# Deeper block rings, four half-steps of one-hots, and the second sort's offsets added by ScalarE

### Which function is being tuned?

```python
def L0(input, heads, tails, rel, W_self, b_self, W_rel, b_rel):
    h_self = input @ W_self.T + b_self
    H_all = jnp.einsum('rod,nd->rno', W_rel, input) + b_rel[:, None, :]   # 16 relations
    msg_to_heads, msg_to_tails = H_all[rel, tails], H_all[rel + R, heads]
    agg = segment_sum(msg_to_heads, heads, N) + segment_sum(msg_to_tails, tails, N)
    return relu(h_self + agg)

def gcn_conv(x, W, b, src, dst, w):          # used twice in L1, then rows are normalised
    h = x @ W
    deg = segment_sum(w, dst, N)
    dinv = where(deg > 0, rsqrt(deg), 0)
    return segment_sum(h[src] * (dinv[src] * w * dinv[dst])[:, None], dst, N) + b

x = layernorm(x + L0(x, src, dst, edge_type, ...))
x = layernorm(x + L1(x, edge_index, edge_weight, ...))
```

### What was edited?

The rings of source one-hots and weighted one-hots grow from 16 to 32 places, that of block sums from 6 to 12; weighted one-hots are made 8 chunks ahead instead of 4. The three rings move to another region of SBUF. The edge one-hots get four half-steps of four chunks instead of two, and both engines that make them run two half-steps ahead instead of one. In the second sort TensorE no longer adds the offsets of the eight groups to the positions with an identity matmul; ScalarE adds them, one activation per group with the offset as bias, while it copies the positions out of PSUM into one of two SBUF buffers, from which VectorE's predicated copy reads. TensorE's next tile of positions waits for ScalarE's copy instead of VectorE's.

```diff
--- before.py
+++ after.py
@@ -60,9 +60,9 @@
 KX = KT // 2
 KI = 1024
 DUMPS = 16
-KRING = 16
-ARING = 6
-EARLIER = 4
+KRING = 32
+ARING = 12
+EARLIER = 8
 LATER = 2
 SCANS = 5
 SCAN = TILES // SCANS
@@ -70,6 +70,7 @@
 SLOTS = 8
 HALF = SLOTS // 2
 HALVES = CH // HALF
+HELD = 4
 
 BANKS = 4
 EARLY = 2
@@ -241,14 +242,15 @@
         records = flat_g[:, 0:2 * COLS].rearrange("p (j w) -> p j w", w=2)
 
         with ExitStack() as over:
-            onehot = over.enter_context(nc.sbuf_tensor("onehot", [P, 1024], F32R))[:, :].rearrange("p (h k f) -> p h k f", h=2, k=HALF)
+            onehot = over.enter_context(nc.sbuf_tensor("onehot", [P, HELD * HALF * P], F32R))[:, :].rearrange("p (h k f) -> p h k f", h=HELD, k=HALF)
         rings = sb("rings", [P, 1024 + 3 * NR * P + 4 * P])
         bias_raw = rings[:, 0:2 * D].rearrange("p (b f) -> p b f", b=2)
         bias_b = bias_raw
         second = rings[:, 1024:]
-        hotS = region_r[:, 0:KRING * P].rearrange("p (b f) -> p b f", b=KRING)
-        hotW = second[:, 0:KRING * P].rearrange("p (b f) -> p b f", b=KRING)
-        accA = second[:, KRING * P:(KRING + ARING) * P].rearrange("p (b f) -> p b f", b=ARING)
+        hotS = region_b[:, 0:KRING * P].rearrange("p (b f) -> p b f", b=KRING)
+        hotW = region_b[:, KRING * P:2 * KRING * P].rearrange("p (b f) -> p b f", b=KRING)
+        accA = region_b[:, 2 * KRING * P:(2 * KRING + ARING) * P].rearrange("p (b f) -> p b f", b=ARING)
+        place_c = second[:, D * 2:D * 2 + 2 * CH].rearrange("p (b j) -> p b j", b=2)
         grouped = second[:, 3 * NR * P:3 * NR * P + 4 * P].rearrange("p (b f) -> p b f", b=2)
         pos0, work0, work1, place = [second[:, i * CC[0]:(i + 1) * CC[0]] for i in range(4)]
         place_i = place.bitcast(I32)
@@ -633,11 +635,45 @@
                                                     ACT.Copy, scale=v[:, j:j + 1])
                 last.then_inc(s_plane, 1)
 
+            apart = [0]
+
+            def equal(into, values, done):
+
+                for i in range(HALF):
+                    nc.scalar.activation(into[:, i, :], lane[:, :], ACT.Abs, scale=-1.0,
+                                         bias=values[:, i:i + 1]).then_inc(s_apart, 1)
+                apart[0] += HALF
+                act.wait_ge(s_apart, apart[0])
+                nc.scalar.activation(into, into, ACT.Relu, scale=-1.0, bias=one[:, 0:1]).then_inc(done, 1)
+
+            def hots(step):
+                h = step - HALVES
+                if step == HALVES:
+                    act.wait_ge(s_lists[1], 1)
+                act.wait_ge(s_prod, (step - HELD + 1) * HALF)
+                equal(onehot[:, step % HELD], lane1[:, h * HALF:(h + 1) * HALF], s_hot1)
+
+            def placed_again(t):
+
+                act.wait_ge(s_pos, TILES + t + 1)
+                if t >= 2:
+                    act.wait_ge(s_ext, TILES + t - 1)
+                for g in range(NG):
+                    at = (g % 4) * GC
+                    last = nc.scalar.activation(place_c[:, t % 2, g * GC:(g + 1) * GC], psum[6 + g // 4][:, at:at + GC],
+                                                ACT.Identity, bias=sm[:, 8, t, g:g + 1])
+                last.then_inc(s_moved, 1)
+
             carried = 0
             for h in range(HALVES):
+                for c in range(h * HALF, (h + 1) * HALF):
+                    if PLACE_AT <= c < PLACE_AT + 2 * TILES and (c - PLACE_AT) % 2 == 0:
+                        placed_again((c - PLACE_AT) // 2)
                 while carried * RC < routed((h + 1) * HALF + AHEAD_ROUTES):
                     carry(carried)
                     carried += 1
+                if h >= HALVES - 2:
+                    hots(h + 2)
                 act.wait_ge(s_prod, (h + 1) * HALF)
                 parts = ps_deg[h % 2][:, 0:2 * HALF].rearrange("p (k w) -> p w k", w=2)
                 nc.scalar.copy(degpart[:, h * HALF:(h + 1) * HALF], parts[:, 0, :]).then_inc(s_dcol, 1)
@@ -656,22 +692,6 @@
                         act.wait_ge(s_sum, i + 1)
                         nc.scalar.copy(kept.rearrange("p (x k) -> p x k", x=2), halves).then_inc(s_sumc, 1)
 
-            def equal(into, values, done):
-
-                for i in range(HALF):
-                    nc.scalar.activation(into[:, i, :], lane[:, :], ACT.Abs, scale=-1.0,
-                                         bias=values[:, i:i + 1]).then_inc(s_apart, 1)
-                apart[0] += HALF
-                act.wait_ge(s_apart, apart[0])
-                nc.scalar.activation(into, into, ACT.Relu, scale=-1.0, bias=one[:, 0:1]).then_inc(done, 1)
-
-            def hots(step):
-                h = step - HALVES
-                if step == HALVES:
-                    act.wait_ge(s_lists[1], 1)
-                act.wait_ge(s_prod, (step - 1) * HALF)
-                equal(onehot[:, step % 2], lane1[:, h * HALF:(h + 1) * HALF], s_hot1)
-
             def hot_sources(q):
                 k = q * HALF
                 if q == 0:
@@ -681,10 +701,10 @@
                 at = k % KRING
                 equal(hotS[:, at:at + HALF, :], laneK[:, k:k + HALF], s_hotS)
 
-            apart, sources = [0], [0]
-            for step in range(HALVES - 1, 2 * HALVES):
-                if step + 1 < 2 * HALVES:
-                    hots(step + 1)
+            sources = [0]
+            for step in range(HALVES, 2 * HALVES):
+                if step + 2 < 2 * HALVES:
+                    hots(step + 2)
                 if step == PICKED_AT:
                     act.wait_ge(s_picked, 2)
                     nc.scalar.copy(wK.rearrange("p (x k) -> p x k", x=2), halves).then_inc(s_pickc, 1)
@@ -1118,10 +1138,10 @@
                     link(nc.vector.memset(posf, -1.0))
                 if PLACE_AT < c <= PLACE_AT + 2 * TILES and (c - PLACE_AT) % 2:
                     t = (c - PLACE_AT) // 2
-                    dve.wait_ge(s_pos, TILES + t + 1)
+                    dve.wait_ge(s_moved, TILES + t + 1)
                     nc.vector.copy_predicated(posf.rearrange("p (h j) -> p h j", h=2),
                                               oh[:, t, :].bitcast(I16).rearrange("p (h j) -> p h j", h=2),
-                                              ps[:, 6:8, 0:CH // 2]).then_inc(s_ext, 1)
+                                              place_c[:, t % 2, :].rearrange("p (h j) -> p h j", h=2)).then_inc(s_ext, 1)
                     dve.wait_ge(s_ext, TILES + t + 1)
                 if c == ENDED_AT - 1:
                     link(nc.vector.tensor_scalar(kb[:, 11, :], sm20[:, 0, 2, :], -1.0, None, ALU.add))
@@ -1189,9 +1209,9 @@
                 n, h = divmod(step, HALVES)
                 which = lane_of[n][:, h * HALF:(h + 1) * HALF].unsqueeze(2).to_broadcast([P, HALF, P])
                 lanes = lane[:, :].unsqueeze(1).to_broadcast([P, HALF, P])
-                if step >= 2:
-                    dve.wait_ge(s_prod, (step - 1) * HALF)
-                nc.vector.tensor_tensor(onehot[:, step % 2], lanes, which, ALU.is_equal).then_inc(s_hot, 1)
+                if step >= HELD:
+                    dve.wait_ge(s_prod, (step - HELD + 1) * HALF)
+                nc.vector.tensor_tensor(onehot[:, step % HELD], lanes, which, ALU.is_equal).then_inc(s_hot, 1)
 
             def hot_blocks(c):
                 for k in range(incidences(c), incidences(c + 1)):
@@ -1229,9 +1249,10 @@
             nc.vector.tensor_tensor(pair_r[:, :, 1], w0, pair_r[:, :, 0].bitcast(F32), ALU.subtract).then_inc(s_pairl, 1)
             dve.wait_ge(s_hev, GEMMS)
             hots(0)
+            hots(1)
             for c in range(2 * CH):
-                if c % HALF == 0 and c // HALF + 1 < HALVES:
-                    hots(c // HALF + 1)
+                if c % HALF == 0 and c // HALF + 2 < HALVES:
+                    hots(c // HALF + 2)
                 hot_blocks(c + EARLIER)
                 if c % 2 and c >= 3:
                     add(c // 2 - 1)
@@ -1393,11 +1414,7 @@
                     nc.tensor.matmul(into, notbefore[:, :], onehotT[d][:, t, h * half:(h + 1) * half],
                                      start=True, stop=False)
                     mm = nc.tensor.matmul(into, ones_h[:, :], runcount[d][:, t, h * half:(h + 1) * half],
-                                          start=False, stop=(d == 0))
-                    if d:
-                        mm = nc.tensor.matmul(into.rearrange("p (g c) -> p g c", c=GC), ident[:, :],
-                                              sm[:, 8, t, 4 * h:4 * h + 4].unsqueeze(2).to_broadcast([P, 4, GC]),
-                                              start=False, stop=True)
+                                          start=False, stop=True)
                 mm.then_inc(s_pos, 1)
 
             def first_sort():
@@ -1424,7 +1441,7 @@
                 if PLACE_AT <= c < PLACE_AT + 2 * TILES and (c - PLACE_AT) % 2 == 0:
                     t = (c - PLACE_AT) // 2
                     pe.wait_ge(s_delta, 2)
-                    pe.wait_ge(s_ext, TILES + t)
```

(3 more changed lines are left out.)

### Where does the old version spend its time?

One profiled execution on the slowest core, in us unless ns is written; L12 is line 12 of the kernel. 1 busy time (PEld: TensorE's weight loads), 2 busy tenths in 40 slices (PEclk: granted clock), 3 DMA queues, 4 the chain that ended last, 5 costly groups with the idle time before them and its releaser, 6 DMA issues. The chain is left out here.

```text
span 3396.3 us, 47980 instructions
## 1 busy us (share of the span) xinstructions
PE 3142.9 (93%) x13336; PEld 2084.6 (61%) x13336; DVE 2227.0 (66%) x5045; ACT 1694.3 (50%) x4799; POOL 2013.4 (59%) x1984
## 2 busy tenths in 40 slices
PE   5999999999997989999999889989999999879998
PEld 4888888888863545455554334445545544469987
DVE  7422323232356599889888756898888888765565
ACT  3200000000000079898888117978989888643444
POOL 0677777777637567777777747666666666500000
PEclk9999999999998999999999999999999999989999
DMA  3333333333334556666666658978999889925553
GB/s 143 110 125 117 127 129 116 125 116 128 120 93 142 152 162 185 185 189 187 189 189 183 196 127 245 267 228 256 269 261 264 258 259 262 223 89 185 171 172 114
DMA packets 350224, 599.22 MB, mean 176 GB/s; under 512 B 62952, under 2 KB 196352, under 8 KB 349452
## 3 DMA queue, kind: packets, MB, share of 16 engines
q0 software_dynamic: 127536, 350.62, 36.9%
q1 hardware_dynamic: 221736, 244.85, 22.2%
q10 hardware_dynamic: 692, 0.68, 0.1%
HBM read 436.64 MB, written 159.29 MB: 175 GB/s over the span
## 5 line engine op out<-in xcount | busy, mean ns | idle before, releaser
L564 POOL DMA_INDIRECT region_k<-table,lists x1328 | 1364.2, 1027 | 660.8 <-PE ps L1529 394.8
L1529 PE MATMUL ps<-region_k,onehot 128*128 128x512 f32 x2656 | 1419.5, 625 | 10.4 <-DMA region_k<-table,lists 7.1
L531 POOL DMA_INDIRECT sorted<-region_k,rings x625 | 625.5, 1001 | 284.2 <-issue 189.7
L1539 PEld LDWEIGHTS ps<-rings,region_k 128*128 128x128 f32 x2048 | 301.7, 192 | 444.7 <-issue 417.0
L1380 PE MATMUL ps<-w_hi,x_hi 128*128 128x512 f32 x1360 | 530.9, 390 | 34.3 <-DVE w_lo L793 34.3
L805 DVE TENSOR_TENSOR region_s<-ps,rings 128x512 f32<-128x512 f32 x280 | 193.6, 692 | 543.2 <-PE ps L1382 543.2
L1381 PE MATMUL ps<-w_lo,x_hi 128*128 128x512 f32 x1360 | 530.3, 390 | 0.0
L1382 PE MATMUL ps<-w_hi,x_lo 128*128 128x512 f32 x1360 | 530.2, 390 | 0.0
L1226 DVE TENSOR_TENSOR region_a<-ps,region_a 128x512 f32 x664 | 455.1, 685 | 100.0 <-PE ps L1529 81.6
L1529 PEld LDWEIGHTS ps<-region_k,onehot 128*128 128x128 f32 x2656 | 412.8, 194 | 84.0 <-issue 61.9
L632 ACT ACTIVATE slot_r<-hot_r,pair_r 128x128 fp32r<-128x128 f32 x1328 | 452.8, 390 | 0.0
(11 more groups left out here) (303 smaller groups left out, 3613.1 us busy)
## 6 DMA issues: line engine op xcount, KB each, us to landing
table<-region_s SPq DMA_DIRECT2D x160, 512.0 KB, 2.8
matrix<-rings SPq DMA_DIRECT2D x1024, 64.0 KB
region_b<-matrix SPq DMA_DIRECT2D x80, 640.0 KB, 3.9
region_k<-table,lists POOLq DMA_INDIRECT x1328
sorted<-region_k,rings POOLq DMA_INDIRECT x625, 2.2
region_b<-in_wrelT_dram SPq DMA_DIRECT2D x8, 1024.0 KB
region_k<-in_wrelT_dram SPq DMA_DIRECT2D x8, 1024.0 KB
region_b<-in_xT_dram SPq DMA_DIRECT2D x1, 5000.0 KB, 14.9
```

The source lines that it names most:

```text
L531: pool.indirect_dma_start(sorted0[:, :], bass.IndirectOffsetOnAxis(ap=place_i[:, j:j + 1], axis=0), records[:, j, :], None).then_inc(s_put ...
L564: pool.indirect_dma_start(gathered[:, slot, :], None, tables[n][:, :], bass.IndirectOffsetOnAxis(ap=idx_of[n][:, c - n * CH:c - n * CH + 1 ...
L1529: nc.tensor.matmul(psum[pair % BANKS], hot.bitcast(F32), gathered[:, slot, :], start=(c % 2 == 0), stop=(c % 2 == 1)).then_inc(s_prod, 1)
L1539: nc.tensor.matmul(ps_inc(c, k), hotS[:, k % KRING, :], hotW[:, k % KRING, :], start=True, stop=True).then_inc(s_inc, 1)
```

### How fast was the old version?

| what | number |
|---|---|
| median of 3 runs (lowest to highest) | 3383.41 us (3374.04 to 3386.45) |
| the profiled execution | 3398.06 us, span 3396.3 us |
| TensorE matmul busy | 3142.9 us (93%) |
| VectorE busy | 2227.0 us (66%) |
| ScalarE busy | 1694.3 us (50%) |
| GpSimd busy | 2013.4 us (59%) |
| mean granted clock of TensorE | 0.979 |
| TensorE busy from 1040 to 2970 us | 1769.3 of 1930 us |
| edge loop, first to last edge product | 990.4 to 2970.2 us |
| offsets of the second sort (L1398), first to last | 1086.6 to 1157.4 us |

### What was expected?

TensorE was taken to bound the kernel where the change acts. Terms of about 40 us (second pass), 8 us (first pass) and 12 us (second sort) sum to 60 us, giving 3325 us, between 3290 and 3370.

### Faster or slower?

New time over old: 0.9764, so faster.

The changed kernel takes 3302.3 us (median of 4 runs, 3299.67 to 3312.82) beside 3384.93 us of the kernel before (4 runs): the ratio is 0.9764, with a 95% interval of 0.973 to 0.9799. It is faster by 82.6 us. The profiled span went from 3396.3 to 3311.1 us, with a granted clock of 0.979 and 0.977.

What follows compares the result with a forecast made beforehand.

Steps and rivals of the forecast that it cites:

- three terms: Whole kernel: second pass about 40 us, first pass 8 us, second sort 12 us, together 60 us less.
- The second pass: Edge loop's second pass: deeper rings remove most waits for block writes and block sums, about 40 us less.
- The second sort: Second sort: offset matmuls leave TensorE, ScalarE makes 160 small copies; a tile falls from 3.6 to about 3.0 us, 12 us.
- The first pass: First pass: four half-steps remove VectorE's 77.0 us wait for a free half-step of one-hots; 8 us less.
- That step: First pass: four half-steps end VectorE's wait, so its sums come less late to TensorE; 8 us.
- sign of lost time: First pass: TensorE's weight loads wait 55.5 us for VectorE's late sums; 8 us counted.
- The feared way out: Writes bound by DMA engines, deeper rings only move the wait, and sort tiles stretch; about 3400 us, slower given 0.07.
- Its other half: Second sort: the eight copies and their hand-overs stretch each tile to 5 us, part of the about 3400 us case.

### Why was the prediction right, and where it was not?

**The main cause.** The ring of block sums had six places, and VectorE, which adds up the blocks, had to wait for a write to DRAM to land before it could use a place again. The kernel before with twelve places for block sums and no other part of the change takes 3318.8 instead of 3384.7 us: 65.9 of the 82.6 us that the change brings. With everything changed except that ring, the kernel takes 3365.1 us. Putting the offsets of the second sort on ScalarE brings the rest: with the identity matmuls back on TensorE the changed kernel takes 3321.9 us, 19.6 us more.

The forecast was 3325 us, between 3290 and 3370, and the measured 3302.3 us lies inside; the direction was right. Its sum was 60 us, in three terms, of which two were too small and one brought nothing.

**The second pass: right mechanism, size too small.** The prediction took VectorE's wait for block writes and TensorE's wait for block sums behind it as the cost, and counted 40 us, a little over half of TensorE's 65.2 us, because the DMA engines were 90% busy. TensorE's wait for block sums did fall by 40.0 us, to 25.2 us, but the second pass became 70.9 us shorter. The prediction also said that the change can win TensorE's idle time and the matmuls it removes, hardly more. That missed how the time is recorded: 43.1 us came out of TensorE's idle time and 27.8 us out of its busy time, with the same matmuls. They did not run faster: the median step from one start to the next, 0.43 us behind a matmul of 512 columns and 0.11 us behind one of 128, is the same in both traces. Matmul records overlap and their ends are modelled, so a matmul that starts a little late lengthens the busy time and shows no idle time.

A DMA share of 0.89 did not mean that the engines had nothing more to give: the share went to 0.94, and the rate from 257 to 279 GB/s. The better measure, seen afterwards, was VectorE's own wait. It was busy for 767.9 us and waited 76.6 us for writes, together 844.5 of 887.0 us; being in order, each of these waits held back all the work behind the sum. 64.7 us of the wait went, and the pass became 70.9 us shorter. With twelve places alone it was 65.1 and 71.6 us. Between the whole change and the same with six places it is 60.4 and 63.7 us, while TensorE's wait for sums differs by only 33.4 us.

How the six places ran out can be seen on VectorE's timeline of the kernel before (start, length, engine, line, operation, and in brackets the idle time before it):

```profile
2642.25 0.78 DVE L1210 SCALAR_TENSOR_TENSOR rings<-rings,region_k,ps 128x128 f32<-128x128 f32 x2
...
2643.46 0.78 DVE L1210 SCALAR_TENSOR_TENSOR rings<-rings,region_k,ps 128x128 f32<-128x128 f32 x2
...
2645.01 0.34 DVE L1210 SCALAR_TENSOR_TENSOR rings<-rings,region_k,ps 128x128 f32<-128x128 f32 x1
...
2645.78 0.34 DVE L1210 SCALAR_TENSOR_TENSOR rings<-rings,region_k,ps 128x128 f32<-128x128 f32 x1
2646.47 0.35 DVE L1210 SCALAR_TENSOR_TENSOR rings<-rings,region_k,ps 128x128 f32<-128x128 f32 x1 [0.35 <-DMA matrix<-rings]
...
2647.85 0.78 DVE L1210 SCALAR_TENSOR_TENSOR rings<-rings,region_k,ps 128x128 f32<-128x128 f32 x2
...
2649.20 0.35 DVE L1210 SCALAR_TENSOR_TENSOR rings<-rings,region_k,ps 128x128 f32<-128x128 f32 x1 [0.31 <-DMA matrix<-rings]
```

The sum at 2649.20 needs the place of the sixth sum before it, the second of the pair that starts at 2643.46 and ends at 2644.24: 4.96 us had gone by. The sum at 2646.47 needs the place of the one that began at 2642.25 and took 0.34 us, 3.9 us before. On average a sum came every 887.0 / 1024 = 0.87 us, so six places left 6 x 0.87 - 0.34 = 4.9 us for a write. From the end of a sum to the landing of its write the trace shows 4.05 us at the median and 5.6 us at the 95th percentile (808 of the 1,024 writes, those whose 16 landing marks are all recorded). A usual write thus fitted, but a slow one, or a burst of sums closer than 0.87 us, did not, and VectorE waited 129 times. Twelve places at the new pace of 816.1 / 1024 us leave 9.2 us.

**The second sort: right, a little better than forecast.** The prediction said that eight copies on ScalarE take 2 us per tile, that TensorE waits for them, and that a tile falls from 3.6 to about 3.0 us, 12 us in all. Measured are 16.9 us; a tile went from 3.62 to 2.78 us, from its first matmul of positions to that of the next tile. Groups of the kernel after over the 20 tiles (busy us and mean ns of one, then idle time before):

```profile
L663 ACT ACTIVATE rings<-ps,region_k 128x83 f32<-128x83 f32 x160 | 37.5, 346 | 26.5 <-PE ps L1416 26.5
```

Waits of the same stretch:

```profile
PEld ps L1414 <- issue: 16.8, 19, 0.9
DVE region_k L1142 <- ACT rings L663: 15.1, 20, 1.8
```

The 160 copies keep ScalarE busy for 37.5 us, 1.88 us per tile, on an engine that had been busy for 2.5 of 75.6 us there. TensorE's weight loads do wait for them before the next tile, 16.8 us in all, named "issue" in the trace: in one tile the eight copies ran from 1112.44 to 1114.32 us, and the next weight load for positions began at 1114.43. Most of that wait was hidden, because the edge products in front were still running. The first matmul of positions started 0.71 us after the edge matmul before it, at the median, instead of 0.43 us, which is some 0.28 us per tile or 5.6 us in all. TensorE's busy time went from 75.6 to 56.6 us, which outweighs that. The Trainium skill, in "ScalarE: Activation LUTs", section "What ACT_TABLE_LOAD costs", gives 280 ns plus 0.833 ns per column for an activation with a bias per partition, and 93 ns of overlap between neighbours. By that, 83 columns are an estimated 349 ns, and eight in a row 2.1 us; the trace has 346 ns and 1.88 us, so the single one agrees and the row is somewhat faster.

**The first pass: wrong.** The prediction counted 8 us for the four half-steps, since VectorE waited 77.0 us for room for one-hots and was late with its sums. That step failed. With two half-steps put back, the changed kernel takes 3305.1 us beside 3302.3 us, no difference that the runs can show. VectorE's wait only moved: in the routing stretch it waited 55.3 us for room for one-hots before and 70.9 us for the next product after, because TensorE, busy for 641 of 671 us there, sets the pace. Here an engine's wait for the engine that bounds the stretch was no cost to be won back.

The prediction took the weight loads' wait for sums as a sign of lost time. Waits of the kernel before in the routing stretch:

```profile
DVE onehot L1194 <- PE ps L1529: 55.3, 45, 3.1
...
PEld ps L1528 <- DVE region_a L1226: 30.8, 47, 2.6
PE ps L1528 <- DMA region_k<-table,lists: 25.1, 37, 1.8
...
PE ps L1528 <- DVE region_a L1226: 2.4, 3, 2.0
```

Weight loads overlap matmuls here (347 us of them and 641 us of matmuls lie in 671 us): the weight loads waited 30.8 us for VectorE's sums, the matmuls 2.4 us on the record. Of TensorE's 30.4 us of recorded idle time in this stretch, 25.1 us were waits for gathered rows, and those no ring of one-hots shortens.

The routing stretch itself was 671.4, 666.1 and 667.4 us in the three traces with two half-steps and 679.7, 673.3 and 679.6 us in those with four, so the deeper ring seems to cost some 9 us in that stretch. The stretch behind it varied from 185.4 to 196.6 us and gave part of it back. Whether the four half-steps are a loss at all, and by what path, was not settled.

**The feared way out.** The prediction named deeper rings that only move the wait because writes are bound by the DMA engines. For nearly all of the pass it did not happen: the wait fell to 11.9 us. But those 11.9 us lie wholly in the pass's last 20 us, where the writes that VectorE waited for took 7.5 us and more, so there the deeper ring did run full. Its other half, copies that stretch each sort tile to 5 us, did not happen either: a tile takes 2.78 us.

### What carries over to other kernels?

A ring whose places are freed by a DMA needs enough places for the time from issue to landing at the pace at which places are used, bursts included; compare the two numbers before anything else. In this kernel the in-order engine that waited was busy or waiting for writes nearly all of the stretch, and its own wait gave the size of the gain, in three comparisons; the recorded wait of TensorE gave little more than half, since late starts of matmuls can hide in its busy time. A wait of TensorE's weight loads is not a wait of its matmuls: look at both before counting it. When several rings are deepened at once, it can be that only one matters, here the one whose wait ends at a DMA, and that the waits of the other engines fall with it without being causes.

### What did the runs show of the hardware that was not expected?

A 64 KB block write from SyncE's queue, in rows of 512 bytes, freed its place 3.9 and 5.0 us after the sum had ended, in the two cases read from the timeline with the DMA engines 89% busy; over the pass the median from the end of the sum to the landing was 4.05 us. The Trainium skill, in "DMA: Bandwidth & Descriptors", section "Anatomy of one DMA — SWDGE (gpsimd) path", gives a fit of 2.0 us plus the bytes at 436 GB/s for a DMA issued by GpSimd, mostly the time until the write is confirmed; for 64 KB that would be an estimated 2.2 us. These writes took about twice that, on another queue and on engines shared with the gathers. Their issue began 0.2 us after the end of the sum, at the median; what part of the rest is queueing or confirmation no run here separates.

A mean DMA share of 0.89 left room: with only the sums' ring deepened the same bytes went in 815.4 instead of 887.0 us, at a share of 0.94.
